# LoRA B rows in every fourth partition with an empty lane, q stored ahead of the first pair, B halves made behind the second FFN step, another load order in the first two chunks

**Profile.** How to read it: one execution, slowest core, us unless ns; L and a number is a source line. 1 busy time by engine, 2 the same in 40 slices (tenths; PEclk the granted TensorE clock), 3 DMA queues, 4 the chain that set the end, 5 groups by cost and what they waited for, 6 DMA issues and landing times.

```text
span 1130.4 us, 24948 instructions
## 1 busy us (share of the span) xinstructions
PE 1051.8 (93%) x9462; PEld 741.6 (66%) x9462; DVE 598.0 (53%) x1253; ACT 372.6 (33%) x496; POOL 122.0 (11%) x100
## 2 busy tenths in 40 slices
PE   6678689899999999999999999999999999999986
PEld 5547448576675867667586766758576775858633
DVE  4662545636355473735537473553646455464445
ACT  4445334414132241413233241423324041322345
POOL 0110201001020100102010110101011020101100
PEclk9789889999999999999999999999999999999999
DMA  9989696626646572654657374465637456463110
GB/s 337 246 283 225 145 249 171 120 69 160 115 106 128 135 138 74 155 111 114 124 138 132 88 155 98 133 116 139 119 102 147 95 139 118 128 119 88 45 39 37
DMA packets 139317, 151.96 MB, mean 134 GB/s; under 512 B 71921, under 2 KB 111602, under 8 KB 137362
## 3 DMA queue, kind: packets, MB, share of 16 engines
q1 hardware_dynamic: 123058, 122.64, 49.0%
q10 hardware_dynamic: 16224, 28.85, 8.4%
HBM read 88.90 MB, written 8.39 MB: 86 GB/s over the span
## 4 chain that ended last, share of the span: by engine, by line
PE 43%; SPq 13%; DVE 11%; DMA 10%; issue 9%; ACTq 7%; ACT 7%; DVEq 0%; POOL 0%
DMA b_raw<-in_b_all 6%; ACTq L824 6%; PE ps_u L716 6%; PE ps_o L685 6%; PE ps_o L681 6%; PE ps_o L682 6%; SPq L387 5%; ACT b_hi L853 4%; SPq L410 3%; PE ps_g L578 3%; SPq L371 3%; PE ps_u L580 3%; DMA stage<-in_fuT 2%; DVE q L1139 2%; PE ps_o L527 2%
## 5 line engine op out<-in xcount | busy, mean ns | idle before, releaser
L1390 POOL TENSOR_TENSOR act_area<-gact,act_area 128x512 f16<-128x512 f32 x96 | 121.7, 1268 | 938.5 <-DVE act_area L1150 938.5
L527 PE MATMUL ps_g<-x_hi,wg_hi 128*128 128x256 f16 (+1 forms) x508 | 141.0, 278 | 12.3 <-DVE wg_lo L1059 9.1
L681 PE MATMUL ps_o<-wd_both,act_area 128*128 128x512 f16 (+1 forms) x352 | 135.5, 385 | 17.8 <-POOL act_area L1390 17.8
L529 PE MATMUL ps_g<-x_hi,wg_lo 128*128 128x256 f16 (+1 forms) x508 | 140.7, 277 | 0.0
L528 PE MATMUL ps_g<-x_lo,wg_hi 128*128 128x256 f16 (+1 forms) x508 | 140.7, 277 | 0.0
L527 PE MATMUL ps_u<-x_hi,wu_hi 128*128 128x256 f16 (+1 forms) x508 | 140.2, 276 | 0.0
L528 PE MATMUL ps_u<-x_lo,wu_hi 128*128 128x256 f16 (+1 forms) x508 | 139.4, 274 | 0.0
L529 PE MATMUL ps_u<-x_hi,wu_lo 128*128 128x256 f16 (+1 forms) x508 | 139.3, 274 | 0.0
L685 PE MATMUL ps_o<-wd_both,act_area 128*128 128x512 f16 (+1 forms) x352 | 135.3, 384 | 0.0
L682 PE MATMUL ps_o<-wd_both,act_area 128*128 128x512 f16 (+1 forms) x352 | 135.1, 384 | 0.0
L1147 DVE SCALAR_TENSOR_TENSOR gact<-ps_u,gact 128x512 f32<-128x512 f32 x64 | 43.8, 684 | 172.0 <-ACT gact L880 172.0
(11 more groups left out here) (186 smaller groups left out, 2303.5 us busy)
## 6 DMA issues: line engine op xcount, KB each, us to landing
b_raw<-in_b_all SPq DMA_DIRECT2D x120, 204.0 KB, 4.0
b_gu<-b_hi SPq DMA_DIRECT2D x120, 172.0 KB, 5.8
qhT_area<-in_a_d_all SPq DMA_DIRECT2D x128, 88.0 KB, 2.1
b_gu<-b_lo SPq DMA_DIRECT2D x60, 172.0 KB, 8.6
x_stage<-in_xc SPq DMA_DIRECT2D x16, 512.0 KB, 3.8
xres<-in_x SPq DMA_DIRECT2D x30, 256.0 KB, 2.7
out<-xres SPq DMA_DIRECT2D x30, 256.0 KB, 2.1
x_stage<-in_a_gu_all SPq DMA_DIRECT2D x112, 64.0 KB, 2.8
```

Source lines behind the costliest of these rows:

```text
L527: pe.matmul(psum_out, l_hi, r_hi, start=first, stop=False)
L529: return pe.matmul(psum_out, l_lo, r_hi, start=False, stop=last)
L681: pe.matmul(o, hi, w_hi, start=(k == 0), stop=False)
L1390: nc.gpsimd.tensor_tensor(act_lo[0:M, 2 * p:2 * p + n].rearrange("p a n -> p (a n)"), gact[0:M, p % 2, 0:n].rearrange("p a n -> p (a n)"), ...
```

**Timings so far.**

| what | us |
|---|---|
| median of 3 runs (lowest to highest) | 1133.43 (1132.88 to 1137.67) |
| the profiled execution, its own time | 1132.17 |
| its span | 1130.4 |
| TensorE (PE) busy | 1051.8 (93%) |
| VectorE (DVE) busy | 598.0 (53%) |
| ScalarE (ACT) busy | 372.6 (33%) |
| GpSimd (POOL) busy | 122.0 (11%) |

**Reference program.**

```python
def lora_add(base, inp, A, B):
    Ab = A[layer_idx][lora_indices]; Bb = B[layer_idx][lora_indices]
    t = jnp.einsum('bri,bni->bnr', Ab, inp)
    return base + jnp.einsum('bor,bnr->bno', Bb, t) * 0.5
gate = lora_add(jnp.einsum('bnh,fh->bnf', x, W_gate), x, A_gate, B_gate)   # H = 512, F = 1376
up   = lora_add(jnp.einsum('bnh,fh->bnf', x, W_up), x, A_up, B_up)
act  = jax.nn.silu(gate) * up
y    = lora_add(jnp.einsum('bnf,hf->bnh', act, W_down), act, A_down, B_down)
...
g = bitlinear(y, w_gate); u = bitlinear(y, w_up)      # rows of y to int8, weights to -1, 0, 1
out = x + bitlinear(jnp.square(jax.nn.relu(g)) * u, w_down)
```

**Modification.** The B rows of `b_gu` and `b_d` go to every fourth partition, slot l in partitions l, l+4, and so on, instead of 32 partitions in a row; the fourth lane stays empty, and GpSimd fills both tiles with zeros at the start, and VectorE the tiles of the t rows. The contraction of the LoRA matmuls has 128 rows instead of 96, and the transposed t rows are ordered to match. From chunk 2 on q is stored before the first pair is multiplied, and both B halves are made behind the second FFN step instead of behind the fourth pair. In chunk 1 they are made behind all pairs, and the FFN weight pieces are rounded in other groups. In chunk 0 ScalarE issues all weight loads and the first spreads of `b_hi`, ahead of the down weights; SyncE issues the spreads of `b_lo`, and the gather of the A rows of the down product behind them; the first loads of the FFN weights go out after the third pair instead of after the last. The small scale tiles become columns of one tile (left out here, like the renamed axes of the two transposes).

```diff
     GRP = CH // (2 * TB)
...
     SLOT = 3
-    SR = 2 * R
-    LR = SLOT * SR
+    LANES = 4
+    LR = LANES * 2 * R
...
         t_d = sb("t_d", [P, TILES, 2, 1, R], F32)
-        texp_gu = sb("texp_gu", [P, TILES, G2, SLOT, R, 2], F16)
-        texp_d = sb("texp_d", [P, TILES, 1, SLOT, R, 2], F16)
+        texp_gu = sb("texp_gu", [P, TILES, G2, R, 2, LANES], F16)
+        texp_d = sb("texp_d", [P, TILES, 1, R, 2, LANES], F16)
...
         ABS_BEFORE, ABS_FIRST = 5, 8
-        ROUND_AFTER = [(), (), (), (), (0, 1), (2, 3, 4)]
-        ROUND_LATER = [(5, 6), (7, 8, 9), (10, 11, 12)]
+        ROUND_AFTER = [(), (), (), (), (0, 1), (2, 3)]
+        ROUND_LATER = [(4, 5, 6, 7, 8), (9, 10, 11, 12)]
...
                     for g in range(GRP):
-                        sp.dma_start(b_gu[slot * SR:(slot + 1) * SR, g, c0:c1],
+                        sp.dma_start(b_gu[slot:P:LANES, g, c0:c1],
...
                     for g in range(GRP):
-                        sp.dma_start(b_d[slot * SR:(slot + 1) * SR, g, :],
+                        sp.dma_start(b_d[slot:P:LANES, g, :],
...
             load_x(0)
-            for n in range(2):
-                sp.dma_start(piece_view(0, n), piece_dram(wgT, wuT, wdT, n)).then_inc(s_stage[n], 16)
...
             gather_b(expert, s_braw, *B_RANGES[1])
-            gather_a_d(expert)
-            sp.wait_ge(s_bhi, 1)
-            spread_b_gu((0, 2), b_hi, s_bgu_first, *B_RANGES[0])
+            sp.wait_ge(s_zero, 2)
...
             spread_b_gu((1,), b_lo, s_bgu_first, *B_RANGES[0])
+            gather_a_d(expert)
...
+            def spread_first_b_hi():
+                c0, c1 = B_RANGES[0]
+                act.wait_ge(s_zero, 1)
+                act.wait_ge(s_bhi, 1)
+                for slot in (0, 2):
+                    for g in range(GRP):
+                        act.dma_start(b_gu[slot:P:LANES, g, c0:c1],
+                                      b_hi[g:P:GRP, c0:c1]).then_inc(s_bgu_first, 16)
...
                     for g in range(GRP):
-                        act.dma_start(b_d[slot * SR:(slot + 1) * SR, g, :],
+                        act.dma_start(b_d[slot:P:LANES, g, :],
...
                         weight_hi(NGU + 5)
-                for n in range(ABS_BEFORE):
-                    load_piece(1, n)
+                        for m in range(ABS_BEFORE):
+                            load_piece(1, m)
...
                         a_d_hi(1)
-                    if n == 3:
-                        b_hi_next(2)
...
                         ternary(m)
+                b_hi_next(2)
...
                             a_d_hi(i)
-                        if n == 3 and not last:
-                            b_hi_next(i + 1)
...
                         relu_gate(FSTEPS * (i - 2) + n, n, n % 2, bank, fresh=third and n < 2)
+                        if n == 1 and not last:
+                            b_hi_next(i + 1)
...
-            for n in range(2, 10):
+            for n in range(8):
...
             act.dma_start(mask[:, :, :, :].rearrange("p b c r -> p (b c r)"), own_mask).then_inc(s_const, 16)
-            load_piece(0, 10)
-            for n in range(6):
+            for n in range(4):
                 weight_hi(n)
-            for n in range(11, NGU):
+            for n in range(8, 11):
                 load_piece(0, n)
+            weight_hi(4)
+            weight_hi(5)
+            load_piece(0, 11)
+            weight_hi(6)
+            weight_hi(7)
+            load_piece(0, 12)
+            load_piece(0, 13)
             a_gu_hi(0)
-            for n in range(6, 10):
-                weight_hi(n)
+            weight_hi(8)
+            weight_hi(9)
             b_hi_first(0)
-            for n in range(NGU, NGU + 3):
-                load_piece(0, n)
+            spread_first_b_hi()
+            load_piece(0, NGU)
+            load_piece(0, NGU + 1)
...
             weight_hi(11)
-            for n in range(NGU + 3, NP):
+            b_hi_first(1)
+            for n in range(NGU + 2, NP):
                 load_piece(0, n)
-            b_hi_first(1)
...
             v.memset(minus_magic[:, :], -MAGIC).then_inc(s_ones, 1)
+            v.memset(texp_gu[:, :, :, :, :, :].rearrange("p s c r b l -> p (s c r b l)"), 0.0)
+            v.memset(texp_d[:, :, :, :, :, :].rearrange("p s c r b l -> p (s c r b l)"), 0.0)
...
                 dve.wait_ge(masked, 2 * n)
-                v.tensor_copy(texp[:, s, :, 0], src).then_inc(hi_made, 1)
-                v.tensor_copy(texp[:, s, :, 1], src)
+                v.tensor_copy(texp[:, s, :, :, :, 0], src).then_inc(hi_made, 1)
+                v.tensor_copy(texp[:, s, :, :, :, 1], src)
                 dve.wait_ge(hi_made, n)
-                v.tensor_tensor(texp[:, s, :, 2], src, texp[:, s, :, 0], ALU.subtract).then_inc(rows_made, 1)
+                v.tensor_tensor(texp[:, s, :, :, :, 2], src, texp[:, s, :, :, :, 0], ALU.subtract).then_inc(rows_made, 1)
...
                         weight_scales()
-                        b_lo_part(4, 0, B_ALL)
...
                 split_x(2)
-                for m in ROUND_LATER[0]:
-                    ternary_round(m)
+                b_lo_part(4, 0, B_ALL)
...
                 t_gu_rows(2, 1)
-                for m in ROUND_LATER[1]:
+                for m in ROUND_LATER[0]:
...
                 tst_d_copy(1)
-                for m in ROUND_LATER[2]:
+                for m in ROUND_LATER[1]:
...
                 d_scale(i - 1, 1)
+                q_store(i - 1, 0)
+                q_store(i - 1, 1)
+                dve.wait_ge(s_d, TILES * i)
...
                     if kind == "p":
-                        if n == 0:
-                            dve.wait_ge(s_d, TILES * i)
                         act_pair(i, n, bank)
-                        if n == 0:
-                            q_store(i - 1, 0)
-                            q_store(i - 1, 1)
...
                             a_d_lo(i)
-                        if n == 3 and not last:
-                            b_lo_part(i + 3, 0, B_ALL)
...
                         h_block(FSTEPS * (i - 2) + n, n, n % 2, bank, hbuf)
+                        if n == 1 and not last:
+                            b_lo_part(i + 3, 0, B_ALL)
...
             split_x(0, first=True)
-            for n in range(6):
+            for n in range(8):
...
             a_gu_lo(0)
-            for n in range(6, 8):
-                weight_lo(n)
+            weight_lo(8)
+            weight_lo(9)
...
             t_gu_rows(0, 1)
-            for n in range(8, 10):
-                weight_lo(n)
+            b_lo_part(1, *B_RANGES[0])
             tst_gu_copy(0)
-            b_lo_part(1, *B_RANGES[0])
...
+            nc.gpsimd.memset(b_gu[:, :, :].rearrange("p g n -> p (g n)").bitcast(F32), 0.0).then_inc(s_zero, 1)
+            nc.gpsimd.memset(b_d[:, :, :].rearrange("p g n -> p (g n)").bitcast(F32), 0.0).then_inc(s_zero, 1)
...
             with pool.Fori(1, NCH) as i:
```

More of the change, by code:

```diff
@@ L62, in adaln_ffn @@
     B_RANGES = [(0, G2 * F0), (G2 * F0, B_ALL)]
-    assert CB * R == P and SR == 32
+    assert CB * R == P and LR == P and GRP == LANES
     def b_col(c, m):
@@ L148, in adaln_ffn, with columns @@
         idx = sb("idx", [1, NB], I32)
[L149 to L169, removed]
+        small = sb("small", [P, 64], F32)
+        free = iter(range(0, 64))
+        def columns(n):
+            at = [next(free) for _ in range(n)][0]
+            return small[:, at:at + n]
+        dmax, dclip, drec, dscale = [columns(TILES) for _ in range(4)]
+        dx, dx2k, hunit, hmax, hclip, hrec, hscale, ounit = [columns(2 * TILES) for _ in range(8)]
+        wsum3, wmean, wscale = [columns(3) for _ in range(3)]
+        kgg, kggu, kd, magic, minus_magic = [columns(1) for _ in range(5)]
         ps_g = [psum(f"ps_g{i}", [P, 512], F32) for i in range(2)]
@@ L204, in adaln_ffn @@
         s_ones = sem("ones_made")
+        s_zero = sem("b_lanes_cleared")
         s_abs = sem("w_abs_summed")
@@ L547, in turn_t_gu @@
                         mm = pe.transpose(ps_xh[0:LR, (s * G2 + c) * P:(s * G2 + c + 1) * P],
-                                          texp_gu[:, s, c].rearrange("p l r b -> p (l r b)"), id16[:, :])
+                                          texp_gu[:, s, c].rearrange("p r b l -> p (r b l)"), id16[:, :])
                 mm.then_inc(s_tt, 1)
@@ L693, in turn_t_d @@
                     mm = pe.transpose(ps_xh[0:LR, s * P:(s + 1) * P],
-                                      texp_d[:, s, 0].rearrange("p l r b -> p (l r b)"), id16[:, :])
+                                      texp_d[:, s, 0].rearrange("p r b l -> p (r b l)"), id16[:, :])
                 mm.then_inc(s_ttd, 1)
```

**Forecast.** TensorE was taken to set the time, busy for 1051.8 of 1130.4 us. Gains of 11 + 6 + 8 - 1 + 2 = 26 us led to a forecast of 1107 us, range 1096 to 1121 us.

**Effect.** Faster: a run takes 2.6% less time than it did.

| | before | after |
|---|---|---|
| median of 4 runs, us (lowest to highest) | 1133.16 (1131.03 to 1137.67) | 1104.62 (1104.07 to 1105.97) |
| ratio after to before, 95% interval | | 0.9738 (0.9719 to 0.9758) |
| span of the profiled execution, us | 1130.4 | 1104.1 |
| TensorE's granted clock, mean of the span | 0.979 | 0.987 |

The median falls by 28.5 us, the span of the profiled execution by 26.3. The first fence is from the page of the kernel after: its slices, the main DMA queue (packets, MB, share of 16 engines), and the spreads of the B rows (KB each, median us to landing).

The account below looks back on a forecast made before the run.

Parts of the forecast that it names:

- two large amounts: Waits of TensorE: 11 us from the sixth pair in middle chunks; 6 us in chunk 0 plus 8 us in chunk 1.
- The halves behind the second FFN step: Middle chunks: the sixth pair's 12 waits, 14.0 us in all, shrink as the FFN product comes before B; 11 us gained.
- The earlier q: q stored before the first pair from chunk 2 on: given nothing, since TensorE does not wait for it.
- The layout: LoRA matmuls with the wider contraction: given nothing, since no column count changes.
- The order of chunks 0 and 1: Chunk 0: earlier spreads shorten the first LoRA product's wait, 6 us; chunk 1: the down product's wait for the last pair, 8 us.
- The clearing: Start of the kernel: filling the B tiles with zeros on GpSimd may cost 1 us.
- The clock: TensorE's clock: fewer pauses may give back 2 us.

**Why the time came out as forecast, though several of the steps behind it failed.**

The time fell from 1133.16 to 1104.62 us; the prediction said 1107. Its two large amounts, 11 us in the middle chunks and 14 us in the first two, were near the measured 12.9 us in chunks 3 to 15 and 13.3 us in chunks 0 to 2. It named a cause for each; the first was a cause, but not the only one and not a needed one, and the second brought nothing that the runs can see beside the layout. That the sum came out is in part luck: in both places a part of the change that had been given nothing brought the amount.

**The main cause.** In chunks 3 to 15 the gain is the wait of the sixth pair for a PSUM bank, 14.0 us before and none after; new small waits for GpSimd take 2.7 us back, and 1.6 of the 12.9 us lie in no wait that the trace names. The bank came free only when VectorE had made the product of the second FFN step, and that stood behind the low half of the LoRA B rows. Two parts of the change each take this wait away alone. With only the halves moved behind that FFN step the kernel took 1116.67 us, 15.2 less than the kernel before in the same round; with only q stored earlier it took 1113.89 us, 18.3 less. Since either is enough, the two do not add: with all of the change but the halves put back the time was 1103.73 us, no more than with them moved. In the first three chunks the largest cause is the layout of the B rows: with it alone the kernel took 1124.06 us, 7.8 less than the kernel before in the same round, and with the old layout in the changed kernel 1115.20 us, 10.6 more than after. The earlier q alone and the layout alone add up to 26.1 of the 28.5 us. The layout alone gives 8.5 of the 13.3 us of the first three chunks; the rest is not split by a run. Chunk 2 has the moved halves and the earlier q already (with the halves alone it took 70.4 instead of 72.9 us), and one profile of chunks 0 and 1 is good to 3 us.

**The halves behind the second FFN step, forecast at 11 us: right, but not needed.** The chain of the waits was read rightly, and the move alone gives the forecast amount: chunks 3 to 15 took 837.4 instead of 848.8 us. What came back as new waits for GpSimd was small, 2.7 us in the changed kernel.

**The earlier q, forecast at nothing: wrong.** The prediction's reason was that TensorE does not wait for q. It doesn't, but SyncE's queue does: the transposes of q stand ahead of the gather of the B rows, and ScalarE waited for those rows. In the kernel before, ScalarE sat idle for 28.5 us in front of the high half, 14 times, some 2 us each; with q alone earlier this was 2.6 us, once. In one middle chunk the B gather was issued 7.1 us before the fourth pair's activation (712.14 and 719.28) and with q earlier 11.7 us before (695.42 and 707.09). Two microseconds earlier at ScalarE were enough to free the bank in time, and TensorE then showed no wait in chunks 3 to 15, which took 832.4 us. The row was in sight: the high half in the kernel before carried "1.86 <-DMA b_raw<-in_b_all", and the prediction left it unused.

**The layout, forecast at nothing: wrong.** The reason given, that a contraction of 128 rows instead of 96 changes no column count, holds: the LoRA matmuls of gate and up took 193 ns instead of 192. The step that failed is that it looked at TensorE alone. The layout makes the transfers cheaper. At the same 151.96 MB and the same packets, the share of the main DMA queue fell from 49.0% to 37.6% with the layout alone, and a spread of the low half landed in 2.1 instead of 8.6 us. In chunks 0 and 1 the DMA engines were nearly always busy (the share is 0.83 to 1.11 in the rows of the first 113 us of the kernel before; a row can come out above 1). With the layout alone the first LoRA product waited 5.2 instead of 8.7 us for its spread rows, and the down product of chunk 1 waited 6.5 instead of 10.8 us for the last pair. The FFN pieces of 512 KB that are loaded into the stage buffer also landed in 6.7 instead of 8.7 us (gate) and 7.2 instead of 10.8 us (up), though not all loads came sooner: the first dense weights took as long as before, and the gate pieces of 512 KB that go elsewhere landed in 9.7 instead of 8.7 us. In the middle chunks, at a share of 0.54 before, the layout gave nothing (850.4 against 848.8 us).

By the Trainium skill (SBUF — State Buffer, the section on the DMA port swizzle), the port of a transfer into SBUF follows from bits 2 to 4 and bit 6 of the partition number, so that 32 partitions in a row reach 8 of 16 ports.
**The order of chunks 0 and 1, forecast at 6 and 8 us: wrong as a cause.** With the order before put back into the changed kernel the time was 1106.00 us, 1.4 us more, with overlapping intervals. In chunk 0 the first links are as forecast: the order removes the wait of the first LoRA product (5.1 us with the order put back, none with it), and the first pair is multiplied at 38.77 instead of 43.47 us. But the time is lost again in the same chunk, which ends at 85.0 and 85.2 us. The turned t rows are late by 5.4 instead of 1.3 us, because VectorE makes the low half of the next B rows ahead of them, behind a high half for which ScalarE now waits 8.7 us on spreads; and the down product waits as long for the last pair (8.2 and 8.6 us). In chunk 1 that wait fell from 10.8 to 6.8 us, but to 6.5 with the order put back. What the order could give, the layout had given already: by the end of chunk 1 all kernels with the new layout stood at 147.8 to 153.3 us, and all with the old one at 158.6 to 162.0, whatever their order. The order alone was not run.

**The clearing, forecast at a cost of 1 us: nearly nothing.** The two fills took 4.68 and 0.95 us on GpSimd, and with the layout and its clearing alone an early VectorE step beside them took 1.57 instead of 0.69 us, but TensorE's first matmul started at 9.3 instead of 9.1 us.

**The clock, forecast at 2 us: more than that, but not apart from the waits.** The prediction named no row for the size. In the first three chunks TensorE was busy for 184.0 us before and for 177.0 after, with the same matmuls (3 of some 1660 are missing from the trace after), so 7.0 of the 13.3 us are work done faster. The mean granted clock was 0.87, 0.90 and 0.94 in the three chunks before, and 0.91, 0.91 and 1.00 after; a mean below 1 is a stretch partly at the lower of the two levels, 1.2 instead of 2.4 GHz. The four matmuls that end chunk 1 took 634 ns each before, at a granted clock of 0.50, after TensorE had waited 10.8 us at 125 to 136 us and again 4.9 us, and some 392 ns after, at 1.00. No run changes the clock by itself: with the halves put back the busy time was 180.9 us and the idle time 3.4 us less than after, and chunk 2 ended at about the same time (222.1 and 221.6 us).

**What to carry to other kernels.**

When a wait has a chain behind it, walk the whole chain back, through the DMA queue's order too, before giving an early step no value: here a store that TensorE never waited for was worth as much as the step that it did wait for. Parts of a change that cure the same wait don't add, so a gain is put to one of them only when it was tried alone and also taken out. And look at which partitions a transfer writes: spreading the same bytes over every fourth partition took 11 points off the main queue's share of the DMA engines (49.0% to 37.6%).

**What the runs showed that had not been expected.**

The partitions that a transfer writes set its cost. With 32 partitions in a row the spreads of 172 KB landed in 5.8 us (high half) and 8.6 us (low half); with 32 partitions at a step of four they landed in 2.2 and 2.1 us, in the same order of work, with the same bytes and the same partitions read. The empty fourth lane cost TensorE nothing that could be seen: in the middle chunks the LoRA part of the down product took 391 ns on average with 96 rows and with 128.

Moving the halves costs the middle chunks a little where q is already early: 835.9 us with the move and 831.1 without, and in the kernel before 837.4 for the move alone against 832.4 for q alone. Of these 5 us the new waits for GpSimd are 2.7 to 2.9; the rest is open, and the whole times don't tell the kernels apart (1104.62 and 1103.73 us).
